# VectorE, ScalarE and GpSimd reordered in a kernel's last stages, and unread products added to TensorE's stream

### Which function is being tuned?

```python
    x = x + _L0_xattn_ref(_layernorm(x, axis=-1), ctx_1024, ...)   # 3 iterations over 8192 context rows
    x = x + _L0_attn_ref(_layernorm(x, axis=-1), L0_attn_w_qkv, ...)
    x = x + _L0_ffn_ref(_layernorm(x, axis=-1), L0_ffn_proj_w, ...)
    ...
        # self-attention, H = 16, D = 32
        qkv = x @ w_qkv.T
        q = _rmsnorm(_rope(q), q_norm_w)
        k = _rmsnorm(_rope(k), k_norm_w)
        attn = jnp.einsum('bqhd,bkhd->bhqk', q, k) * scale
        attn = jnp.where(causal[None, None], attn, -jnp.inf)
        attn = jax.nn.softmax(attn, axis=-1)
        out = jnp.einsum('bhqk,bkhd->bqhd', attn, v).reshape(B, T, C)
        return out @ w_out.T
    ...
        # experts: 6, of width 256; the weights of a row are zero but for its top 2
        expert_weights, q = _router(x, proj_w, anchors, routing_temp)
        h = jax.nn.gelu(jnp.einsum('btd,edh->bteh', x, w1))
        out = jnp.einsum('bteh,ehd,bte->btd', h, w2, expert_weights)
```

### What was edited?

- q and k: POOL does the addition of tile n+1 ahead of the subtraction of tile n. `turn_qk` and `keep_qk` follow three tiles behind `qkv`, not two, and PE makes the third and fourth turn of the layer norm ahead of `qkv(1)`.
- Heads: `low_p` goes from POOL to DVE, `keep_m` from DVE to ACT, and `pv(15)` ahead of three of the four parts of the output projection.
- Experts: `hidden(0)` comes ahead of the router's products, `hidden` runs five blocks ahead of `expert_out`, not four, and ACT makes the high half of block q+1 ahead of GELU of block q+4.
- Unread products on PE: ten of 128x128 in f32 as its first ones; 12 and 3 of 128x512 in f16 around the first turns of the first norm in the tail; 3, 5, 5, 5 ahead of the turns of the second norm and 5 behind them.
- In the second iteration a small scaling on DVE comes two tiles later.

```diff
--- before.py
+++ after.py
@@ -575,21 +575,13 @@
                                    qk3[n % 2][:, :, 0], ALU.subtract).then_inc(qk3_low, 1)
 
             for n in range(2 * TT):
-                head_add(n)
+                if n == 0:
+                    head_add(0)
                 head_scale(n)
+                if n + 1 < 2 * TT:
+                    head_add(n + 1)
                 head_low(n)
 
-            def low_p(h, g):
-                a, b = P_SPAN[g]
-                pool.wait_ge(e_set, 2 * h + g + 1)
-                pool.wait_ge(p_high, 2 * h + g + 1)
-                if h >= 2:
-                    pool.wait_ge(pv_mm, h - 1)
-                pool.tensor_tensor(p_lo[h % 2][:, a:b], e32[h % 2][:, a:b], p_hi[h % 2][:, a:b], ALU.subtract).then_inc(p_low, 1)
-
-            for h in range(H):
-                low_p(h, 0)
-                low_p(h, 1)
             row_powers(1 + TT)
 
         @block.scalar
@@ -801,10 +793,10 @@
                                bias=st[:, 78:79]).then_inc(head_rms, 1)
                 if n + 1 < 2 * TT:
                     head_squares(n + 1)
-                if n >= 2:
-                    keep_qk(n - 2)
+                if n >= 3:
+                    keep_qk(n - 3)
                 head_high(n)
-            for n in range(2 * TT - 2, 2 * TT):
+            for n in range(2 * TT - 3, 2 * TT):
                 keep_qk(n)
 
             act.wait_ge(tail_set, 3)
@@ -812,6 +804,10 @@
                 act.wait_ge(qkv_mm, 2 * TT + i + 1)
                 act.activation(v_high[:, i, :, 0:HD], ps[i][:, :].rearrange("p (h d) -> p h d", h=H), ACT.Copy,
                                scale=S_V).then_inc(v_high_set, 1)
+
+            def keep_m(h):
+                act.wait_ge(m_turned, h + 1)
+                act.activation(qa_rows(h, slice(96, P)), S_BANK[2][96:P, :].bitcast(F16)[:, K:2 * K], ACT.Copy).then_inc(m_kept, 1)
 
             def exps(h, g):
                 a, b = P_SPAN[g]
@@ -828,11 +824,14 @@
                 act.wait_ge(att_set, 4 * (g + 1))
                 act.activation(att16[:, g, :, 0], att32[g % 2], ACT.Copy).then_inc(att_high, 1)
 
+            keep_m(0)
             for h in range(H):
                 exps(h, 0)
+                if h + 1 < H:
+                    keep_m(h + 1)
+                exps(h, 1)
                 if h >= 6 and h % 4 == 2:
                     att_halves((h - 6) // 4)
-                exps(h, 1)
             att_halves(HG - 1)
 
             def keep_xn(i):
@@ -857,9 +856,14 @@
             act.activation(rope_t[:, 2, 128:128 + TT * NE], rope_t[:, 2, 64:64 + TT * NE], ACT.Exp).then_inc(router_exps, 1)
             for q in range(4):
                 gelu(q)
-            for q in range(12):
+            def weighed_high(q):
                 act.wait_ge(hw_set, q + 1)
                 act.activation(hwh[:, 0, q], HW32[(q + 1) % 2], ACT.Copy).then_inc(hw_high, 1)
+
+            weighed_high(0)
+            for q in range(12):
+                if q + 1 < 12:
+                    weighed_high(q + 1)
                 if q + 4 < 12:
                     gelu(q + 4)
 
@@ -1101,9 +1105,12 @@
 
                     if it == 1:
                         tiles(dve, plain, 0, NG - 1)
-                        dve.wait_ge(norm_sum, 3)
-                        dve.tensor_scalar(aw[:, 88:92], ps[6][:, 0:4], S_W ** -2, TINY, ALU.mult, ALU.add).then_inc(norm_in, 1)
-                        tiles(dve, plain, NG - 1)
+                        for j in range(RING):
+                            plain(NG - 1, j)
+                            if j == 1:
+                                dve.wait_ge(norm_sum, 3)
+                                dve.tensor_scalar(aw[:, 88:92], ps[6][:, 0:4], S_W ** -2, TINY, ALU.mult, ALU.add)\
+                                    .then_inc(norm_in, 1)
                     else:
                         tiles(dve, plain, 0, 1)
                         dve.wait_ge(pool_pow, 4)
@@ -1238,9 +1245,13 @@
                 dve.scalar_tensor_tensor(qm[:, h % 4, :, 1], nm, 1 / S_MAX, qm[:, h % 4, :, 0], ALU.mult, ALU.subtract)\
                     .then_inc(m_set, 1)
 
-            def keep_m(h):
-                dve.wait_ge(m_turned, h + 1)
-                dve.tensor_copy(qa_rows(h, slice(96, P)), S_BANK[2][96:P, :].bitcast(F16)[:, K:2 * K]).then_inc(m_kept, 1)
+            def low_p(h, g):
+                a, b = P_SPAN[g]
+                dve.wait_ge(e_set, 2 * h + g + 1)
+                dve.wait_ge(p_high, 2 * h + g + 1)
+                if h >= 2:
+                    dve.wait_ge(pv_mm, h - 1)
+                dve.tensor_tensor(p_lo[h % 2][:, a:b], e32[h % 2][:, a:b], p_hi[h % 2][:, a:b], ALU.subtract).then_inc(p_low, 1)
 
             def normal(pair):
                 src = PV_BANK[pair % 2][:, 0:8 * VW].rearrange("p (h i d) -> p h i d", h=2, i=TT)
@@ -1264,14 +1275,13 @@
                 if h == 0:
                     for i in range(TT):
                         low_v(i)
-                    keep_m(0)
             for h in range(H):
-                if h + 1 < H:
-                    keep_m(h + 1)
+                low_p(h, 0)
                 if h + 2 < H:
                     for k in range(4):
                         s_maximum(h + 2, k)
                     set_m(h + 2)
+                low_p(h, 1)
                 if h >= 3 and h % 2 == 1:
                     normal((h - 3) // 2)
                 if h >= 7 and h % 4 == 3:
@@ -1354,6 +1364,14 @@
                 return pe.transpose(o, i, ident)
 
 
+            def busy(n, bank):
+                for _ in range(n):
+                    mm(bank[:, :], zeros16, tail_w[:, W2, 0])
+
+            pe.wait_ge(ones_set, 1)
+            for _ in range(10):
+                mm(ps[7][:, 0:P], ones[:, :], ones[:, :])
+
             for first_k, half_in in ((0, wqk_in), (C // 2, wqk_rest_in)):
                 pe.wait_ge(half_in, 32)
                 for c in range(C):
@@ -1575,13 +1593,17 @@
                     ins = pe.transpose(bank[:, (h % 8) * P:(h % 8 + 1) * P], qk3[n % 2][:, h].rearrange("p a d -> p (a d)"), ident16)
                 ins.then_inc(qk_turned, 1)
 
+            busy(12, ps[0])
             turn_xn(0, 0)
-            for n in range(3 * TT):
-                if n + 1 < TT:
-                    turn_xn(0, n + 1)
+            busy(3, ps[0])
+            turn_xn(0, 1)
+            qkv(0)
+            turn_xn(0, 2)
+            turn_xn(0, 3)
+            for n in range(1, 3 * TT):
                 qkv(n)
-                if n >= 2 and n - 2 < 2 * TT:
-                    turn_qk(n - 2)
+                if n >= 3 and n - 3 < 2 * TT:
+                    turn_qk(n - 3)
             pe.wait_ge(qk_kept, 2 * TT)
             pe.wait_ge(qk_kept_up, 2 * TT)
             pe.wait_ge(mask_set, 2)
@@ -1663,12 +1685,13 @@
                     s_product(h + 2, 3)
             pe.wait_ge(att_set, H - 2)
             attention_out(0)
-            attention_out(1)
             pv(H - 1)
-            attention_out(2)
-            attention_out(3)
+            for g in range(1, HG):
+                attention_out(g)
             for i in range(TT):
+                busy(5 if i else 3, ps[7])
                 turn_xn(1, i)
+            busy(5, ps[6])
 
             def hidden(q):
                 if q >= 4:
@@ -1693,13 +1716,15 @@
                     if q == 11:
                         ins.then_inc(y_mm, 1)
 
+            pe.wait_ge(xh_low, 2 * TT)
+            hidden(0)
             pe.wait_ge(x32_set, TT)
             for i in range(TT):
                 for c in range(C):
                     ins = mm(ps[3][:, i * NE:(i + 1) * NE], xnT[:, c, i * P:(i + 1) * P], pj[:, c * NE:(c + 1) * NE], c == 0, c == C - 1)
             ins.then_inc(z_mm, 1)
-            for q in range(3):
-                hidden(q)
+            hidden(1)
+            hidden(2)
             pe.wait_ge(w_set, 1)
             for i in range(TT):
                 ins = pe.transpose(ps[6][0:NE, i * P:(i + 1) * P], rope_t[:, 2, 64 + i * NE:64 + (i + 1) * NE], ident)
@@ -1709,14 +1734,15 @@
             pe.wait_ge(pickers_set, 2)
             weight_rows(0)
             weight_rows(1)
+            hidden(4)
             for q in range(12):
                 if q == 0:
                     pe.wait_ge(h_act, 4)
                 expert_out(q)
                 if q % 2 == 1 and q // 2 + 2 < NE:
                     weight_rows(q // 2 + 2)
-                if q + 4 < 12:
-                    hidden(q + 4)
+                if q + 5 < 12:
+                    hidden(q + 5)
 
 
 # ---- launch: one core; inputs and outputs as the reference has them ----
```

### What does the profiler show before the change?

One profiled execution on the slowest core, in us unless ns is written; L12 is line 12 of the kernel. 1 busy time (PEld: TensorE's weight loads), 2 busy tenths in 40 slices (PEclk: granted clock), 3 DMA queues, 4 the chain that ended last, 5 costly groups with the idle time before them and its releaser, 6 DMA issues.

```text
span 1598.8 us, 23716 instructions
## 1 busy us (share of the span) xinstructions
PE 1505.9 (94%) x7342; PEld 693.4 (43%) x7342; DVE 882.1 (55%) x1872; ACT 594.9 (37%) x1129; POOL 162.8 (10%) x258
## 2 busy tenths in 40 slices
PE   8999999999999999999989999999999896776877
PEld 4444444444444444444444444444444343453422
DVE  2477877777426545555533556666555626585312
ACT  2745444444213444433221234444323113584211
POOL 0111111111000000000000000000000203474000
PEclk9999999999999999999999999999999998998688
DMA  8366666655352333311123233333212120001000
GB/s 303 88 184 181 191 179 169 157 147 133 107 123 76 105 105 95 102 59 52 46 66 92 67 105 101 102 99 105 85 47 84 46 67 1 1 9 21 0 0 27
DMA packets 150319, 149.12 MB, mean 93 GB/s; under 512 B 87680, under 2 KB 87936, under 8 KB 150272
## 3 DMA queue, kind: packets, MB, share of 16 engines
q1 hardware_dynamic: 150000, 147.46, 31.8%
q0 software_dynamic: 272, 1.05, 0.2%
HBM read 105.48 MB, written 25.17 MB: 82 GB/s over the span
## 4 chain that ended last, share of the span: by engine, by line
PE 87%; DVE 8%; ACT 2%; issue 1%; DMA 0%; POOL 0%; DVEq 0%; SPq 0%; POOLq 0%; ACTq 0%
PE banks L1351 86%; DVE aw L1231 1%; DVE junk L1237 1%; PE banks L1575 1%; DVE diag L1009 1%; DVE pn L1342 0%; DVE ea L1039 0%; ACT h L825 0%; ACT qu L598 0%; ACT pn L862 0%; PE banks L1354 0%; DVE st L904 0%; DVE junk L1238 0%; DMA pn<-in_wk 0%; DVE hs L877 0%
## 5 line engine op out<-in xcount | busy, mean ns | idle before, releaser
L1351 PE MATMUL banks<-ah,pn 128*128 128x512 f16 x2304 | 530.3, 380 | 6.5 <-DVE ah L1059 6.4
L1351 PE MATMUL banks<-qu,pt 128*128 128x512 f16 x2304 | 529.7, 379 | 5.9 <-DVE qu L1030 3.4
L1351 PEld LDWEIGHTS banks<-ah,pn 128*128 (+1 forms) x2304 | 223.4, 98 | 285.0 <-issue 16.3
L1351 PEld LDWEIGHTS banks<-qu,pt 128*128 128x128 f16 x2304 | 224.8, 98 | 280.8 <-DVE ea L1039 5.4
L678 ACT ACTIVATE ea<-banks,st 128x512 f32<-128x512 f32 x192 | 149.2, 777 | 512.8 <-DVE st L1049 512.8
L1059 DVE SCALAR_TENSOR_TENSOR ah<-ea,st,ah 128x512 f16<-128x512 f32 x192 | 144.3, 752 | 151.8 <-ACT ah L683 151.8
L1351 PE MATMUL banks<-pn 128*128 128x512 f16 (+1 forms) x608 | 186.4, 468 | 26.1 <-DVE pn L1342 17.7
L1047 DVE TENSOR_REDUCE st<-banks 128x1 f32<-128x512 f32 x192 | 132.5, 690 | 109.3 <-PE banks L1351 109.3
L683 ACT ACTIVATE ah<-ea,st 128x512 f16<-128x512 f32 x192 | 138.6, 722 | 81.6 <-DVE st L1057 81.6
L1062 DVE SCALAR_TENSOR_TENSOR acc<-ea,st,acc 128x512 f32<-128x512 f32 x192 | 143.2, 746 | 0.0
L1351 PEld LDWEIGHTS banks<-pn 128*128 128x128 f16 (+1 forms) x608 | 75.5, 127 | 129.7 <-issue 61.5
(11 more groups left out here) (218 smaller groups left out, 1079.5 us busy)
## 6 DMA issues: line engine op xcount, KB each, us to landing
pt<-pt_scratch SPq DMA_DIRECT2D x128, 256.0 KB, 2.6
wr<-weight_units SPq DMA_DIRECT2D x84, 256.0 KB, 2.6
cx<-in_ctx SPq DMA_DIRECT2D x64, 256.0 KB, 2.9
pt_scratch<-pt SPq DMA_DIRECT2D x64, 256.0 KB, 2.9
weight_units<-wr SPq DMA_DIRECT2D x28, 256.0 KB, 3.0
cx<-in_wqkv_t SPq DMA_DIRECT2D x24, 256.0 KB, 2.7
cx<-in_w_t SPq DMA_DIRECT2D x24, 256.0 KB, 2.7
cx<-in_w SPq DMA_DIRECT2D x24, 256.0 KB, 2.7
```

The lines of the kernel that those rows point to most:

```text
L1351: return pe.matmul(o, w, r, start=start, stop=stop, **kw)
```

### What were the times without the change?

| | us |
|---|---|
| time, median of 3 runs | 1598.27 |
| lowest, highest | 1596.26, 1600.45 |
| the profiled execution, time | 1600.77 |
| its span | 1598.8 |
| PE busy | 1505.9 (94%) |
| DVE busy | 882.1 (55%) |
| ACT busy | 594.9 (37%) |
| POOL busy | 162.8 (10%) |

### What happened to the run time?

Change in run time: -3.5%.

| | us |
|---|---|
| time before, median of 4 | 1597.53 |
| time after, median of 4 | 1542.89 |
| lowest, highest after | 1540.58, 1543.10 |
| ratio after to before | 0.9652 (95% interval 0.9635 to 0.9669) |
| span of the profiled execution, before and after | 1598.8, 1541.0 |

A forecast was written before the change was run, and what follows sets the result against it. The prediction took the tail as the place to gain, with PE alternating between lowered-clock work and waits for DVE and ACT. Terms -28 - 5 - 8 + 6 - 3 - 1 = -39 gave 1559 us, range 1540 to 1576.

The forecast's parts named there:

- Experts, 28 us expected: Experts in the tail: new order and one more block ahead remove PE's wait and restore the clock; 8 rounds times about 3.5 us.
- 5 in the norm and first hidden blocks: Stretch from 1486 us, 68 products in 17.64 us at mostly half clock: unread products ahead of it take 5 us off.
- q and k, 8 us expected: q and k stage: POOL's 1.09 us wait each round, filled with the next addition, saves about 8 us, better clock included.
- 6 us lost on VectorE's pace: Heads: low_p on nearly full DVE, partly offset by keep_m leaving and a shorter L1237; DVE sets the pace, 6 us longer.
- 3 gained by the last head's product with v moved up: End of the heads: the last pv, moved up, returns 3 us.
- The front (all that is ahead of the tail), 1 us expected: Start of the kernel: the start returns 1 us.
- The other side, 1604 us: Heads and experts: low_p delays every head 1.5 us (+24), clock stays low, unread products delay turns; 1604 us; slower given 0.02.

### Why was the prediction right, and which of its steps were not?

The prediction said 1559 us, 39 us faster, in a range of 1540 to 1576; the kernel took 1542.9, 54.6 faster, near the lower end of the range. The main cause is the one it named: the order of ScalarE's instructions in the experts. In the kernel before, the GELU of the newest hidden block stood ahead of the high half that TensorE needed next. That swap alone, made in the kernel before, took 1572.5 us, 25.8 less, and the experts' stretch went from 90.2 to 63.1 us. This is about half of the whole gain. Between the two profiled executions the gain is 57.8 us; the 18.8 that the forecast is short of it are 6.7 in q and k, 5.2 in the front, 4.4 in the heads with what follows them, and 2.4 in the experts with the norm ahead of them.

- **Experts, 28 us expected, and 5 in the norm and first hidden blocks: 30.2 and 5.2 measured in the two stretches.** The step held in size and in mechanism; its own rows give 3.85 us a round (7.05 and 2.0, less 5.2) and so 31 for eight, where it put 3.5 and 28. The clock came back with the waits: without any of the unread products the experts still took 59.9 us, as with them (60.0), and with the old orders restored and the unread products kept the clock was back at 0.84 and the experts at 89.1. So the lower clock was a consequence of the waits, and filling the engine beforehand is no cure for it. The hidden blocks' greater lead was not run alone; with ScalarE's swap alone one wait of 1.5 us was left. Of the 5.2 us, the unread products made 3.4. The Trainium skill, "TensorE: Matmul & The Clock Gate", section "What's actually happening", calls the lower clock the default that activity releases; this case agrees: twelve products took 4.69 us behind an idle stretch of 3.35 (granted clock 0.58) and 2.75 where there was none (1.00).
- **q and k, 8 us expected: 14.7 measured.** The mechanism named, GpSimd standing still during a copy on ScalarE, was right and worth 6.7 us: that is what the kernel lost with the old order put back. The term left out what else changed in this stretch. The unread products around the first norm's turns are worth 2.7 us. The last turn of a head's q and k now has one v tile behind it and not two: from its end to the first exponential it is 8.3 us, before 11.4. The rest, some 2 us, would be the earlier third and fourth turns. These last two parts are read from the two traces only; no run took them alone.
- **Heads, 6 us lost on VectorE's pace and 3 gained by the last head's product with v moved up: the step that failed.** The heads' pace did not suffer: 63.5 us from the first to the last exponential, 63.0 with the low halves of the exponentials put back on GpSimd and the copy of the row maxima (m) back on VectorE, 64.7 in the kernel before. VectorE's busy time there rose only from 53.3 to 57.2 us, since that copy left it and its two tiny operations for each head shrank from 0.71 and 0.36 us to 0.18 each. ScalarE, with that copy added, is what is full now (60.9 of 63.5 us). The loss is a single one at the end: the division of the seventh pair of heads stands behind the last low half in VectorE's order, and the output projection behind that division. With the low halves and the copy put back the kernel took 1535.9 us, 7.0 less than the change as made; the stretch behind the last exponential took 9.9 us and not 14.3. So 4.4 us are traced to that end; in the traces another 1.6 lie ahead of the tail, in equal code. That the loss came out near the 6 us forecast is luck, as it arises elsewhere. The product moved up is not separated: with the low halves put back, the stretch behind the last exponential is 4.6 us shorter than in the kernel before, but the diff also makes ScalarE's high halves of the attention (`att_halves`) later by one exponential step, which the list of changes leaves out, and neither was run alone.
- **The front (all that is ahead of the tail), 1 us expected: about 6 measured.** The ten products at the start returned 1.5. The step that failed is that the moved scaling in the second iteration got no term at all: by it one wait of TensorE of 4.0 us is gone, which came back when the scaling was put back. The remaining 0.7 is within what this stretch differs between runs of equal code (1315.6 to 1318.3 us in three others).
- **The other side, 1604 us, did not come near.** It needed a delay of 1.5 us on every head and a clock that stays low in the experts; the heads kept their pace and the clock rose.

### What carries over to other kernels?

Where one engine serves a consumer and takes in new work, put what the consumer waits for ahead of what it doesn't need yet: here that order alone gave 25.8 us of 1598. The waits for the low half went from 17.7 to 1.5 us, and the other 11 us of the experts' 27 came with the clock: TensorE's work there took 61.6 us in place of 72.5, at a granted clock of 0.97 against 0.87. Price an operation that moves to another engine also at the end of the loop, where whatever follows it in program order waits for its last instance: the pace hid the moved low halves, the last head did not. Unread products returned 7.2 us over three places where TensorE waits for others anyway (the start and two norms); they did nothing for the rounds of the experts, where the order closed the gap.

### What did the runs show of the hardware?

The tiny VectorE operation on 128x4, the first of the two for each head, is over only when GpSimd's subtraction is, if it begins while that one runs. In the kernel before (start us, duration):

```profile
1396.63 1.64 POOL L588 TENSOR_TENSOR h<-pn,h 128x768 f16<-128x768 f32 x1 [0.61 <-ACT h L825]
1397.62 0.68 DVE L1237 TENSOR_SCALAR junk<-aw 128x4 f16<-128x4 f32 x1
```

The first ends at 1398.27 us, the second at 1398.30. The same 0.03 us stand between the two ends in all nine instances of this operation that began beside GpSimd in the kernel before (0.68 to 1.56 us long), and in all twelve in the run with the low halves put back on GpSimd (0.36 to 1.66). Where GpSimd was idle when it began, the operation took 0.18 us. So in this kernel its price is what is left of GpSimd's instruction, and its own size doesn't tell it. The Trainium skill, "GPSIMD Engine Reference", section "1. Specifications", lists the SBUF interfaces as shared with VectorE, with contention for VectorE's instructions in a 2-port mode or with two SBUF inputs; whether this operation ran in such a mode no run here shows.

The clock fell once though TensorE was busy without a gap in the records, behind the router's products of six columns, 32 of them by the trace (stretches of 3 us, the kernel after):

```profile
1466.00:1469.00 3.00, 3.00 (x29) 3.00 (x28) 0.00 (x0) 0.00 (x0) 0.00 (x0) 1.00 0.00 0
1469.00:1472.00 3.00, 3.00 (x12) 1.29 (x13) 2.11 (x8) 0.19 (x1) 0.00 (x0) 0.65 0.01 3
```

The 24 products of 512 columns that follow took 7.03 us, first line below; three of the runs with one part of the change put back show the same 7.03. In the run with the scaling of the second iteration put back, the same products stand at the same place, the 32 narrow ones take the same 3.63 us, and the clock stayed at 1.00, second line:

```profile
1469.17 7.03 PE L1361 MATMUL banks<-pn 128*128 128x512 f16 x24
1473.77 5.34 PE L1358 MATMUL banks<-pn 128*128 128x512 f16 x24
```

So the narrow products alone do not make the clock fall; what does stays open.
